# Graph attention, second layer: running sums added in PSUM, edge term in two row groups, four 32-bit words per register load

**Trace summary.** How to read it: one execution, slowest core, us unless ns; L and a number is a source line. 1 busy time by engine, 2 the same in 40 slices (tenths; PEclk the granted TensorE clock), 3 DMA queues, 4 the chain that set the end, 5 groups by cost and what they waited for, 6 DMA issues and landing times. The chain is left out here.

```text
span 9124.6 us, 285421 instructions
## 1 busy us (share of the span) xinstructions
PE 6986.7 (77%) x71183; PEld 5895.1 (65%) x72060; DVE 6467.0 (71%) x22956; ACT 3801.5 (42%) x10913; POOL 6105.6 (67%) x6618
## 2 busy tenths in 40 slices
PE   2666666666777777775588888898889888898866
PEld 2555555555666666662277777777777777777754
DVE  4444444444444444447889999999999999999977
ACT  0322233333333333331155555555555555555544
POOL 2777777777777777772377777777777666666600
PEclk5555555555555555556699999999999999999988
DMA  6333333333333333334455666666655555555521
GB/s 183 84 75 75 75 75 76 76 76 76 77 77 77 77 78 78 78 78 125 147 169 170 171 173 173 174 173 173 172 167 166 163 165 162 162 160 159 156 66 59
DMA packets 1219914, 1116.65 MB, mean 122 GB/s; under 512 B 488326, under 2 KB 1054614, under 8 KB 1219084
## 3 DMA queue, kind: packets, MB, share of 16 engines
q0 software_dynamic: 266640, 701.22, 28.7%
q1 hardware_dynamic: 910334, 399.11, 16.2%
q10 hardware_dynamic: 42878, 15.64, 0.7%
HBM read 924.92 MB, written 190.19 MB: 122 GB/s over the span
## 5 line engine op out<-in xcount | busy, mean ns | idle before, releaser
L588 POOL DMA_INDIRECT e_rows<-kv_table,e_index x3136 | 2972.5, 948 | 1159.7 <-issue 912.5
L588 POOL DMA_INDIRECT g_rows<-table,g_index x3136 | 2975.9, 949 | 955.9 <-issue 911.3
L675 PE MATMUL g_p_sum<-g_wgt,g_hot_f 128*128 128x136 f32 x7040 | 1918.8, 454 | 107.7 <-DVE g_wgt L759 22.4
L675 PEld LDWEIGHTS g_p_sum<-g_wgt,g_hot_f 128*128 128x128 f32 x7040 | 1637.3, 330 | 339.4 <-DVE g_wgt L759 279.0
L648 ACT CAST g_hot_f<-g_hot 128x512 f32<-128x512 bf16 x880 | 543.8, 618 | 2616.7 <-DVE g_hot L639 2606.4
L656 PE MATMUL g_p_hot<-k_ident_b,g_hot 128*128 128x128 bf16 x3520 | 535.1, 307 | 1149.9 <-DVE g_hot L639 1146.5
L1275 PE MATMUL e_p_e<-k_we,e_attr 128*128 128x256 f32 x3520 | 971.6, 399 | 251.5 <-DVE e_ve L1157 197.9
L734 DVE TENSOR_TENSOR g_score<-g_rows,g_p_tgt 128x32 f32<-128x32 f32 x880 | 164.2, 187 | 1325.9 <-POOLq L81 1054.7
L656 PEld LDWEIGHTS g_p_hot<-k_ident_b,g_hot 128*128 128x128 bf16 x3520 | 302.7, 131 | 1224.5 <-DVE g_hot L639 1220.8
L1226 ACT ACTIVATE e_hot_f<-e_p_y,k_ones 128x512 f32<-128x512 f32 x880 | 604.9, 687 | 1044.2 <-PE e_p_y L1294 985.0
L1247 PE MATMUL e_p_sum<-e_wgt,e_hot_f 128*128 128x136 f32 x7040 | 1012.8, 287 | 2.4 <-DVE e_wgt L1183 2.4
(11 more groups left out here) (202 smaller groups left out, 13744.5 us busy)
## 6 DMA issues: line engine op xcount, KB each, us to landing
e_attr<-in_attr_t SPq DMA_DIRECT2D x880, 128.0 KB
e_qblk<-q_table SPq DMA_DIRECT2D x880, 96.0 KB
agg<-g_acc SPq DMA_DIRECT2D x880, 68.0 KB
agg<-e_acc SPq DMA_DIRECT2D x880, 68.0 KB
g_rows<-table,g_index POOLq DMA_INDIRECT x3136
e_rows<-kv_table,e_index POOLq DMA_INDIRECT x3136
g_cols<-in_dst_cols SPq DMA_DIRECT2D x880, 2.0 KB
g_tblk<-tgt SPq DMA_DIRECT2D x880, 6.0 KB
```

The lines of the kernel that those rows point to most:

```text
L588: nc.gpsimd.indirect_dma_start(out=self.rows[:, (slot + 1) % RING, t, :], out_offset=None, in_=self.table, in_offset=bass.IndirectOffsetOn ...
L675: last = nc.tensor.matmul(u.p_sum[p % banks][:, :, :].rearrange("p h c -> p (h c)"), u.hot_f[:, p, t, :], u.wgt[:, p, t, :, :].rearrange(" ...
```

**Starting point.**

| | before |
|---|---|
| median of 3 runs | 9119.87 us (9115.63 to 9121.53) |
| profiled execution, its span | 9126.24 us, 9124.6 us |
| PE, DVE, ACT, POOL busy | 6986.7, 6467.0, 3801.5, 6105.6 us |
| second layer, 4600 to 8600 us: PE, DVE, ACT, POOL busy | 3575.87, 3763.62, 2236.60, 2884.67 of 4000 us |
| granted TensorE clock, 4600 to 8600 us | 1.00 (2.4 GHz) |

**Computes.**

```python
q, k, v = (x @ W + b for each of q, k, v)        # (n, 8 heads, 16)
e = (edge_attr @ We).reshape(-1, H, C)           # 64 attributes per edge
k_j = k[src] + e
v_j = v[src] + e
logits = jnp.sum(q[dst] * k_j, axis=-1) / np.sqrt(C)
m = jax.ops.segment_max(logits, dst, num_segments=n)
ex = jnp.exp(logits - m[dst])
denom = jax.ops.segment_sum(ex, dst, num_segments=n)
alpha = ex / denom[dst]
agg = jax.ops.segment_sum(alpha[..., None] * v_j, dst, num_segments=n)
```

**Change tried.** In the second layer the old sums, multiplied, are added in PSUM: one more matmul with the identity matrix accumulates `scaled` onto `p_sum`, and ScalarE copies the finished sums to `u.acc`; VectorE's add falls away. The edge term, before two matmuls of 128 rows against a block-diagonal matrix (2 x 64 rows, 256 columns), becomes four matmuls of 64 rows and 128 columns, in two halves of the rows that write to two PSUM banks; to make room, `p_run` and `p_node` share a bank. VectorE's `shifted` comes after `prod`, and ScalarE takes `exp` before `hot_t`. In both layers the table `k.need` becomes 32-bit and is loaded four words at a time.

```diff
-U16 = mybir.dt.uint16
+WORDS = 4
...
-        self.words = [nc.vector.alloc_register(f"{name}_word{i}") for i in range(RING)]
+        self.words = [nc.vector.alloc_register(f"{name}_word{i}") for i in range(WORDS)]
...
-        if i == 0:
-            dve.load(self.words, self.k.need[0:1, bass.ds(j, RING)])
-        dve.reg_alu(self.need, self.words[i], 1, ALU.max)
-        dve.reg_alu(self.at, self.words[i], RING - 1, ALU.bitwise_and)
+        if i % WORDS == 0:
+            dve.load(self.words, self.k.need[0:1, bass.ds(j, WORDS)])
+        dve.reg_alu(self.need, self.words[i % WORDS], 1, ALU.max)
+        dve.reg_alu(self.at, self.words[i % WORDS], RING - 1, ALU.bitwise_and)
...
-    p_e = st.ps("e_p_e", [P, TILES, D])
+    p_e_wide = st.ps("e_p_e", [P, TILES, 2 * D])
+    p_e = p_e_wide[:, :, 0:D]
...
-    p_run_flat = st.ps("e_p_run", [P, TILES * H])
-    p_node = st.ps("e_p_node", [P, TILES, H])
+    p_max = st.ps("e_p_max", [P, 512])
+    p_run_flat = p_max[:, 0:TILES * H]
+    p_node = p_max[:, TILES * H:2 * TILES * H].rearrange("p (t h) -> p t h", t=TILES)
...
@@ VectorE
                 if has(s, -1, UNITS):
+                    if has(s, -2, UNITS):
+                        dve.wait_ge(u.acc_done, s - 1)
                     dve.wait_ge(scale_done, s)
                     nc.vector.tensor_tensor(scaled[:, :, :], u.acc[:, (p - 2) % RING, :, :], ...)
...
-                if has(s, -1, UNITS):
-                    q = (p - 1) % RING
-                    if has(s, -1 - RING, UNITS):
-                        dve.wait_ge(u.stored[q], laps(s - 1 - RING, q, RING, 16))
-                    dve.wait_ge(scaled_done, s)
-                    dve.wait_ge(sum_mm, s)
-                    nc.vector.tensor_tensor(u.acc[:, q, :, :], scaled[:, :, :], p_sum.rearrange("p (h c) -> p h c", h=H), ALU.add).then_inc(u.acc_done, 1)
-                if has(s, 0, UNITS):
-                    dve.wait_ge(top_mm, s + 1)
-                    nc.vector.tensor_tensor(shifted[:, b, :, :], logit[:, p, :, :], p_top, ALU.subtract).then_inc(shifted_done, 1)
                 if has(s, 2, UNITS):
                     ...prod...
                 if has(s, 4, UNITS):
                     gather.advance(dve, s + 4, n4)
+                if has(s, 0, UNITS):
+                    dve.wait_ge(top_mm, s + 1)
+                    nc.vector.tensor_tensor(shifted[:, b, :, :], logit[:, p, :, :], p_top, ALU.subtract).then_inc(shifted_done, 1)
...
@@ ScalarE
                     ...scale...
+                if has(s, -1, UNITS):
+                    q = (p - 1) % RING
+                    if has(s, -1 - RING, UNITS):
+                        act.wait_ge(u.stored[q], laps(s - 1 - RING, q, RING, 16))
+                    act.wait_ge(sum_mm, s)
+                    nc.scalar.copy(u.acc[:, q, :, :].rearrange("p h c -> p (h c)"), p_sum).then_inc(u.acc_done, 1)
                     ...high...
+                if has(s, 0, UNITS):
+                    ...exp, moved here from behind hot_t...
                     ...unit_scalars, hot_t...
...
-            staggered(act, 4, 0, step)
+            staggered(act, 4, 1, step)
...
@@ TensorE
                     for t in range(TILES):
-                        last = nc.tensor.matmul(p_sum, hot_f[:, q, t, :], wgt[:, q, t, :, :].rearrange("p h c -> p (h c)"),
-                                                start=(t == 0), stop=(t == TILES - 1))
-                    last.then_inc(sum_mm, 1)
+                        nc.tensor.matmul(p_sum, hot_f[:, q, t, :], wgt[:, q, t, :, :].rearrange("p h c -> p (h c)"), start=(t == 0), stop=False)
+                    pe.wait_ge(scaled_done, s)
+                    nc.tensor.matmul(p_sum, k.ident[:, :], scaled[:, :, :].rearrange("p h c -> p (h c)"), start=False, stop=True).then_inc(sum_mm, 1)
                 if has(s, 1, UNITS):
                     if has(s, 0, UNITS):
                         pe.wait_ge(low_done, s + 1)
+                        pe.wait_ge(newmax_done, s + 1)
...
-                    for i in range(TILES // 2):
-                        last = nc.tensor.matmul(p_e[:, 2 * i:2 * i + 2, :].rearrange("p t c -> p (t c)"), attr[:, n4, i, :], k.we[:, :], start=True, stop=True)
+                    for i in range(2):
+                        for r in range(2):
+                            rows, cols = slice(r * ED, (r + 1) * ED), slice(r * D, (r + 1) * D)
+                            last = nc.tensor.matmul(p_e[:, 2 * r + i, 0:D], attr[rows, n4, i, :], k.we[rows, cols], start=True, stop=True)
...
-        k.need = st.sb("k_need", [1, UNITS + RING], U16)
+        k.need = st.sb("k_need", [1, UNITS + RING], I32)
...
-        "attr_t": attr.reshape(GROUPS, TILES // 2, 2, P, ED).transpose(0, 2, 4, 1, 3)...
+        "attr_t": attr.reshape(GROUPS, 2, TILES // 2, P, ED).transpose(0, 1, 4, 2, 3)...
```

More of the change, by code:

```diff
@@ L1026, in edge_layer @@
     p_top = p_turn[:, P:P + TILES * H].rearrange("p (t h) -> p t h", t=TILES)
-    p_run_flat = st.ps("e_p_run", [P, TILES * H])
-    p_run = p_run_flat[:, :].rearrange("p (t h) -> p t h", t=TILES)
-    p_node = st.ps("e_p_node", [P, TILES, H])
+    p_max = st.ps("e_p_max", [P, 512])
+    p_run_flat = p_max[:, 0:TILES * H]
+    p_run = p_run_flat.rearrange("p (t h) -> p t h", t=TILES)
+    p_node = p_max[:, TILES * H:2 * TILES * H].rearrange("p (t h) -> p t h", t=TILES)
     u.stored = st.ring_sems("e_stored", RING)
@@ L1209, in step @@
                     nc.scalar.copy(high[:, c, :, :], p_run).then_inc(high_done, 1)
+                if has(s, 0, UNITS):
+                    if has(s, -1, UNITS):
+                        act.wait_ge(wgt_done, s)
+                        act.wait_ge(u.acc_done, s)
+                    act.wait_ge(shifted_done, s + 1)
+                    nc.scalar.activation(p_w, shifted[:, b, :, :], ACT.Exp).then_inc(exp_done, 1)
                 if has(s, 4, UNITS):
@@ L1215, in step @@
                     nc.scalar.activation(hot_t[:, n4, :, :], p_x[:, :, :], ACT.Relu, bias=one).then_inc(hot_t_done, 1)
[L1216 to L1221, removed]
                 if has(s, 3, UNITS):
@@ L1252, in step @@
                         pe.wait_ge(low_done, s + 1)
+                        pe.wait_ge(newmax_done, s + 1)
                     pe.wait_ge(run_done, s + 2)
                     gate(pe, pe_passed)
-                    nc.tensor.transpose(p_run_flat[:, :], runmax[:, c, :], k.ident[0:TILES * H, 0:TILES * H]).then_inc(run_mm, 1)
+                    nc.tensor.transpose(p_run_flat, runmax[:, c, :], k.ident[0:TILES * H, 0:TILES * H]).then_inc(run_mm, 1)
                 if has(s, 0, UNITS):
@@ L1282, in step @@
                     pe.wait_ge(low_done, s + 2)
-                    nc.tensor.matmul(p_node[:, :, :].rearrange("p t h -> p (t h)"), one_row[:, :], less_far[:, :], start=True, stop=False)
+                    nc.tensor.matmul(p_max[:, TILES * H:2 * TILES * H], one_row[:, :], less_far[:, :], start=True, stop=False)
                     for t in range(TILES):
@@ L1631 @@
         "x_rows": x_rows, "xT": x_rows.T, "src_cols": src.reshape(GPAD * TILES, P).T, "dst_cols": dst_cols, "last_dst": dst[GE - 1::GE].reshape(1, GROUPS),
-        "dst_rows": dst_rows, "dst_prev_rows": prev_rows, "dst_next_rows": next_rows, "attr_t": attr.reshape(GROUPS, TILES // 2, 2, P, ED).transpose(0, 2, 4, 1, 3).reshape(GROUPS, 2 * ED, GE // 2),
+        "dst_rows": dst_rows, "dst_prev_rows": prev_rows, "dst_next_rows": next_rows, "attr_t": attr.reshape(GROUPS, 2, TILES // 2, P, ED).transpose(0, 1, 4, 2, 3).reshape(GROUPS, 2 * ED, GE // 2),
         "W0": i["L0_gnn_W"], "W0T": i["L0_gnn_W"].T, "att0": att0, "bias0": i["L0_gnn_bias"].reshape(1, D),
```

**Estimate beforehand.** GpSimd's gathers were taken to bound the second layer until about 6400 us, VectorE after that. Add 101 plus load 36 minus 20 gave 117 us saved, about 9003 us, range 8945 to 9075.

**Effect.** Change in run time: -2.3%.

| | before | after |
|---|---|---|
| median | 9120.19 us (9115.63 to 9121.53, 4 runs) | 8910.97 us (8906.79 to 8914.82, 4 runs) |
| ratio, 95% interval | | 0.9771 (0.9754 to 0.9788) |
| profiled execution, its span | | 8914.82 us, 8913.2 us |
| second layer, units that VectorE did from 6400 to 8400 us | 425 | 462 |
| the same stretch, us per unit (2000 us by the count) | 4.71 | 4.33 |

The kernel is 209 us faster, 2.3%; 9003 us were forecast, and 8945 to 9075.

What follows compares the result with a forecast made beforehand.

Steps and rivals of the forecast that it cites:

- the gathers' wait for VectorE: Second layer from 6400 us on: GpSimd idles 234.7 us for VectorE, so at most about 235 us can be saved.
- The add: VectorE, late second layer: removing the add into e_acc saves 0.21 us in each of 480 units, 101 us.
- TensorE would break even: TensorE, second layer: two added identity passes are offset by edge-term halves that may overlap, so no net cost.
- the feared way to a slower kernel: Halves don't overlap, eight weight loads replace four: TensorE needs about 4.9 us a unit, near 9220 us; slower had 0.06.
- The load: VectorE, late second layer: four-word loads leave 0.4 us twice per eight units instead of 1.40, about 36 us saved.
- The 20 us taken back: Deducted from the saving: on ScalarE hot_t waits for exp and so shifted, and near 6400 us the gather floor is close.
- Before 6400 us nothing was expected: Second layer until about 6400 us: gathers issue back to back, only 5.2 us waiting for VectorE, so shorter VectorE steps buy nothing.

**Why the prediction fell short.**

The main cause of the gain: in the last quarter of the run GpSimd's gathers waited for VectorE to free row buffers, 239.9 us in the second layer, and the change shortened VectorE's unit there from 4.71 to 4.33 us by the count of units (4.28 where it does not wait for rows), until the gathers ran back to back; 23.2 us of that wait are left. The difference, 217 us, is the gain of 209 to within 8. Two edits did it, the add taken off VectorE and the cheaper register load: with the add alone put back, everything else of the change in place, the kernel took 8989 us, only 8 us less than the kernel before with the new load alone (8997). Three points of the prediction held, three didn't.

- That the gathers' wait for VectorE is what can be won, at most about 235 us, held. Six variants, each with one part of the change put in alone or put back, bear it out: the lower that wait, the lower the time (192.7 us of wait at 9082 us, 129.6 at 9025, 128.2 at 8997, 113.5 at 8989, 59.4 at 8959, 36.8 at 8923).
- The add was put at 0.21 us a unit, 101 us in 480 units. Its slot was gone in the trace, and with the add alone put back on VectorE the kernel took 8989 us, about 80 us more than with the whole change. That the gathers' limit hides the other 20 is likely, but was not tested.
- That TensorE would break even held: the identity passes cost 0.39 us a unit and the edge term in two row groups saves 1.10 - 0.72 = 0.38. So the feared way to a slower kernel, halves that don't overlap, didn't come. But the split was hardly needed: with the old edge term put back TensorE was busy 1566.90 of 1600 us and the time 8923 us, some 12 to 18 us more, which the noise does not tell from nothing.
- The load was the step that failed most. The prediction took its cost to go by words of any width: eight cost about 2.0 us, so four cost 1.0 and leave 0.4 us of pause, 36 us saved. That is just what four 16-bit words to a load did on the kernel before (0.41 us, 9082 us against 9122). But the change also made the words 32-bit, and these cost far less: four hide wholly behind the product, eight nearly. So all 84 us of pauses went, not 36. The new load alone brought 116 us (8997 against 9113), more than half of the gain by itself.
- The 20 us taken back, for ScalarE's new order and for the gathers' limit near 6400 us, show up nowhere: in the late stretch VectorE had no idle time left before `shifted`. The new order was not tested alone.
- Before 6400 us nothing was expected, since GpSimd issued its gathers without a wait there. That looked at the wrong end of the ring of eight buffers. VectorE waited 13.8 us for the gather queue (POOLq in the lines below) from 4600 to 5000 us, 8.3 from 5000 to 5400, 0.6 from 5400 to 5800 and then not at all. So from about 5400 us on it was falling behind, and the ring hid it for a thousand us: it did 376 units from 4600 to 6400 us, and after the change 381 with the same number of gathers (1435 and 1436). Five units of 4.71 us are 24 us.

VectorE's group of `e_ke`, which takes the gathered rows, from 4600 to 6400 us, first before and then after the change, shows the last point:

```profile
L1150 DVE TENSOR_TENSOR e_ke<-e_rows,e_p_e 128x512 f32<-128x512 f32 x376 | 258.3, 687 | 47.6 <-POOLq L81 22.6 <-issue 5.6
```
```profile
L1154 DVE TENSOR_TENSOR e_ke<-e_rows,e_p_e 128x512 f32<-128x512 f32 x381 | 262.1, 688 | 181.6 <-POOLq L81 167.6 <-issue 7.8
```

An engine that follows the gathers must wait for them. Before, VectorE waited only 22.6 us for the gather queue in 1800 us, which says that for most of that time rows lay ready; after, it waits 167.6 us.

VectorE becomes the slower one only part of the way through the layer. The reason shows in the units that it finishes (its `e_wgt`) in 200 us, early and late, after the change:

```profile
core 0: us, DVE busy (x), PEclk, DMA share, GB/s
4800.00:5000.00 200.00, 29.18 (x41) 1.00 0.60 171
7400.00:7600.00 200.00, 33.28 (x47) 1.00 0.63 180
```

Both stretches have 160 gathers, which are 40 groups of edges. They bring 41 units early and about 47 late, so later groups meet more blocks. At 4.71 us a unit VectorE does 42 in 200 us, at 4.28 us 47. So the limit moves from GpSimd to VectorE on the way, and the shorter unit keeps up nearly to the end.

With the sizes measured, the prediction's sum reads 101 + 84 + 24 = 209 us, and its miss of 92 us (9003 against 8911) is 48 on the load, 24 before 6400 us and the 20 taken back. That this meets the result so closely is partly chance, since not all of the add's 101 us could be shown. Nor do the parts add as they were measured: the load alone gave 116 us, everything but the load 154 (8959 against 9113), together 270, more than the gathers' wait allows. An estimate from the numbers above says why. Both hold up to 24 us that VectorE no longer falls behind before 6400 us (with the load alone it did 381 units by then, too, and 84 + 24 is 108 of the 116). The 154 also hold that the old load costs 0.55 us less per eight units in the changed order, 33 us in 480 units. And 270 - 24 - 33 is 213. Why the old load costs only about 0.85 us per eight units in the changed order, and 1.40 in the old one, was not settled.

**What to carry to other kernels.**

When two engines share the limit through a ring of buffers, read the consumer's wait for the producer, not only the producer's wait for free buffers: once the consumer stops waiting it is the slower one, here a thousand us before the ring was full. Look, too, whether the work per buffer stays the same along the run. When a term of a sum rests on a scalar load, keep its word width apart from its number of words, and time it by the gap that it leaves behind the instruction before it. What bounds a stretch caps the sum of all savings in it.

**What the runs showed of the hardware.**

A register load on VectorE's queue cost far more with 16-bit words than with 32-bit words, and with 16-bit words by their number. From four to eight 16-bit words the pause grew from 0.41 to 1.40 us, 0.25 us a word. From the start of the product to the next instruction, `e_low`, it is 0.60 us without a load, 0.80 with a load of eight 32-bit words and 2.06 with one of eight 16-bit words, each in one unit of a trace.

The Trainium skill, Runtime: NRT & Kernel Launch, section "Instruction fetch mechanics", puts a register load at some 200 ns for each register, bulk loads included; it speaks of the register loads that the runtime puts in. The 16-bit loads here, from the core's own memory, come near that with 0.25 us a word; the 32-bit ones don't: eight of them hold the next instruction back by only 0.20 us behind a product of 0.68 us.

Two 64-row halves of a matmul did overlap: four matmuls of 64 rows and 128 columns took 0.72 us of TensorE's time per unit, where two of 128 rows and 256 columns, as many columns in all, took 1.10, at the same granted clock of 1.00 (2.4 GHz). In the unit of the trace after that begins its edge term at 7403.21 us the eight passes of the four matmuls start in pairs, 6 or 7 ns apart within a pair and 0.11 to 0.21 us from pair to pair.
